# Natural loads and stores of the first layer's rows issued from the sync queue between adjacency loads

**Trace summary.** How to read it: one execution, slowest core, us unless ns; L and a number is a source line. 1 busy time by engine, 2 the same in 40 slices (tenths; PEclk the granted TensorE clock), 3 DMA queues, 4 the chain that set the end, 5 groups by cost and what they waited for, 6 DMA issues and landing times. The chain is left out here.

```text
span 2156.4 us, 31218 instructions
## 1 busy us (share of the span) xinstructions
PE 1319.4 (61%) x9864; PEld 736.6 (34%) x9864; DVE 1434.7 (67%) x4589; ACT 710.8 (33%) x1259; POOL 1297.3 (60%) x1317
## 2 busy tenths in 40 slices
PE   4665652344434433434048789989677598899972
PEld 2332321121212211212024455555344355555541
DVE  3587885866957957758686687665243377777555
ACT  6887855654553664654100000000111000000006
POOL 0016677777777677677677773772476275367302
PEclk8787876666766666656569899999799799999985
DMA  8999976787777767876121222321354131132104
GB/s 350 371 369 388 397 287 255 306 314 295 285 279 297 277 258 258 324 302 231 54 66 44 59 67 57 49 50 28 70 111 103 28 50 36 28 42 50 34 20 136
DMA packets 88555, 378.93 MB, mean 176 GB/s; under 512 B 38848, under 2 KB 57024, under 8 KB 80256
## 3 DMA queue, kind: packets, MB, share of 16 engines
q1 hardware_dynamic: 43840, 281.55, 33.0%
q0 software_dynamic: 44608, 96.29, 17.8%
HBM read 357.83 MB, written 19.92 MB: 175 GB/s over the span
## 5 line engine op out<-in xcount | busy, mean ns | idle before, releaser
L574 POOL DMA_INDIRECT sb_gathered<-in_x,sb_lists x696 | 708.9, 1019 | 247.8 <-issue 208.0
L473 ACT ACTIVATE sb_deg_junk<-sb_adj_rows,sb_deg_bias 128x1024 fp8e4<-128x1024 int32 x512 | 580.2, 1135 | 85.6 <-DMA sb_adj_rows<-in_adj 83.0
L430 PE MATMUL ps_bank<-sb_adj_rows,sb_row_pack 128*128 128x512 fp8e4 x1024 | 336.6, 498 | 393.9 <-DMA sb_adj_rows<-in_adj 258.7
L163 DVE TENSOR_SCALAR sb_adj_rows<-sb_adj_t_bits 128x384 uint16<-128x384 uint16 (+1 forms) x2048 | 387.4, 266 | 149.5 <-PE ps_bank L199 142.6
L199 PE MATMUL ps_bank<-sb_adj_rows,sb_feat_hi 128*128 128x384 f16 x2048 | 392.5, 335 | 120.1 <-DVE sb_adj_rows L163 98.1
L199 PE MATMUL ps_bank<-sb_adj_rows,sb_feat_lo 128*128 128x384 f16 x2048 | 387.1, 333 | 0.0
L430 PEld LDWEIGHTS ps_bank<-sb_adj_rows,sb_row_pack 128*128 128x128 bf16 x1024 | 117.2, 119 | 593.4 <-issue 540.9
L199 PEld LDWEIGHTS ps_bank<-sb_adj_rows,sb_feat_hi 128*128 (+1 forms) x2048 | 202.6, 100 | 272.1 <-issue 116.4
L199 PEld LDWEIGHTS ps_bank<-sb_adj_rows,sb_feat_lo 128*128 (+1 forms) x2048 | 205.0, 100 | 141.8 <-issue 15.2
L262 POOL DMA_INDIRECT sb_gathered<-hidden_product,sb_sum_at x174 | 180.5, 1038 | 67.0 <-issue 52.1
L262 POOL DMA_INDIRECT sb_gathered<-layer_out,sb_sum_at x174 | 174.6, 1004 | 60.3 <-issue 52.4
(11 more groups left out here) (149 smaller groups left out, 1284.0 us busy)
## 6 DMA issues: line engine op xcount, KB each, us to landing
sb_adj_rows<-in_adj SPq DMA_DIRECT2D x64, 4096.0 KB, 14.0
sb_gathered<-in_x,sb_lists POOLq DMA_INDIRECT x696, 6.2
sb_x1c<-layer_out SPq DMA_DIRECT2D x32, 256.0 KB, 3.0
sb_m_nat<-neighbour_max POOLq DMA_DIRECT2D x8, 512.0 KB
layer_out<-sb_m_nat POOLq DMA_DIRECT2D x8, 512.0 KB, 8.0
out<-sb_hid POOLq DMA_DIRECT2D x16, 256.0 KB, 2.8
sb_gathered<-layer_out,sb_sum_at POOLq DMA_INDIRECT x174, 2.7
sb_gathered<-hidden_product,sb_sum_at POOLq DMA_INDIRECT x174, 2.6
```

The source lines that it names most:

```text
L163: last = nc.vector.tensor_scalar(open_bits[buf][:, :, b, :], adj_t_bits[:, bass.ds(q * 2, 2), half * HWD:(half + 1) * HWD], shift[0], 0x40 ...
L430: last = nc.tensor.matmul(pw[t % WORD_BANKS], row_pack[:, k, :], by_word[:, k, :, 0], start=(k == 0), stop=(k == WB - 1))
L473: a(nc.scalar.activation(deg_junk[c % 2][:, :], adj_rows[t % 2][:, c * DP:(c + 1) * DP], ACT.Square, bias=deg_bias[:, :], accum_out=deg_pa ...
L574: pool.indirect_dma_start(gathered[:, G_AT[s] + k, :], None, x, bass.IndirectOffsetOnAxis(ap=lists[par][:, s, k:k + 1], axis=0), bounds_ch ...
```

**Old kernel.**

| what | before |
|---|---|
| median of 3 runs | 2165.38 us (2158.73 to 2172.03) |
| profiled execution: its time | 2157.96 us |
| profiled execution: its span | 2156.4 us |
| TensorE matmul busy | 1319.4 us (61%) |
| VectorE busy | 1434.7 us (67%) |
| ScalarE busy | 710.8 us (33%) |
| GpSimd busy | 1297.3 us (60%) |
| TensorE clock granted, mean | 0.79 of full speed |

**Computes.**

```python
m  = max over the neighbours j of row i of x[j]        # 0 where a row has no neighbour
x1 = layernorm(x + m)                                  # the first layer
h  = relu(x1 @ w_self_0.T + (adj @ x1) @ w_neigh_0.T)
y  = relu(h  @ w_self_1.T + (adj @ h ) @ w_neigh_1.T)
out = layernorm(x1 + y)
```

**Patch.**

`load_natural` and `store_x1` move from GpSimd's program to the sync queue's. In the sync program they stand in the loop over the adjacency loads of group `u`: the loads for group `u - 3` ahead of the adjacency load of tile 2, the store ahead of that of tile 6. The last three groups follow after all adjacency loads. Their waits are the same, now made by the sync queue. The waits of the other engines are unchanged.

```diff
+            NAT_AT = 2
+            STORE_AT = 6
...
             @block.sync
             def _(sync):
-                def group(u):
+                def load_natural(u):
+
+                    for i in range(MB):
+                        sync.wait_ge(max_stored[i], (u + 1) * (ST // MB) * 16)
+                        stand_apart(sync)
+
+                    after(sync, x1_stored, u * 16)
+                    stand_apart(sync)
+                    sync.dma_start(m_nat[:, :, :], group_rows(max_dram, u)).then_inc(nat_landed, 16)
+                    for half in range(2):
+                        sync.dma_start(x_nat[half], group_rows(x, u)[:, half * ST // 2:(half + 1) * ST // 2, :]).then_inc(nat_landed, 16)
+
+                def store_x1(u):
+                    sync.wait_ge(x1_ready, u + 1)
+                    stand_apart(sync)
+                    sync.dma_start(group_rows(x1_dram, u), m_nat[:, :, :]).then_inc(x1_stored, 16)
+
+                def group(u, normed):
                     for t in range(ST):
+                        if t == NAT_AT and normed is not None:
+                            load_natural(normed)
+                        if t == STORE_AT and normed is not None:
+                            store_x1(normed)
 
                         after(sync, words_t_ready, u * ST + t - 1)
                         after(sync, deg_ready, u * ST + t - 1)
                         sync.dma_start(adj_rows[t % 2][:, :], adj[bass.ds((u * ST + t) * P, P), :]).then_inc(adj_landed[t % 2], 16)
-                group(0)
-                if NG > 1:
-                    with sync.Fori(1, NG) as u:
-                        group(u)
+                for u in range(min(3, NG)):
+                    group(u, None)
+                if NG > 3:
+                    with sync.Fori(3, NG) as u:
+                        group(u, u - 3)
+                for u in range(max(0, NG - 3), NG):
+                    load_natural(u)
+                    store_x1(u)
...
-                def group(u, par, before, stored, following):
+                def group(u, par, before, following):
...
-                        if s == 0 and stored is not None:
-                            store_x1(stored)
-                        if s == 2 and before is not None:
-                            load_natural(before)
...
-                store_x1(NG - 2)
-                load_natural(NG - 1)
-                store_x1(NG - 1)
                 pool.wait_ge(x1_stored, NG * 16)
```

More of the change, by code:

```diff
@@ L523, in store_lists @@
                                                 record[:, t, :], None, bounds_check=N - 1, oob_is_err=False).then_inc(records_stored, 16)
[L525 to L540, removed]
                 def store_max(u, s, par):
@@ L602, in _ @@
                 copy_degrees(0, 0)
-                group(0, 0, None, None, True)
+                group(0, 0, None, True)
                 if NG > 2:
-                    group(1, 1, 0, None, True)
+                    group(1, 1, 0, True)
                     if NG > 4:
@@ L609, in _ @@
                                 u = pair * 2 + par
-                                group(u, par, u - 1, u - 2, True)
-                    group(NG - 2, 0, NG - 3, NG - 4, True)
-                group(NG - 1, 1, NG - 2, NG - 3 if NG > 2 else None, False)
+                                group(u, par, u - 1, True)
+                    group(NG - 2, 0, NG - 3, True)
+                group(NG - 1, 1, NG - 2, False)
                 for s in range(ST - 2, ST):
                     store_max(NG - 1, s, 1)
-                store_x1(NG - 2)
-                load_natural(NG - 1)
-                store_x1(NG - 1)
                 pool.wait_ge(x1_stored, NG * 16)
```

**Predicted.** The prediction took no single engine to set the pace in the adjacency loop, GpSimd still waiting for VectorE once a group. It summed 12 us gained and 13 lost to no change: 2166 us, 8 times in 10 between 2140 and 2192.

**Effect.** Change in run time: +2.0%.

The changed kernel took 2207.57 us (median; 2202.90 to 2207.83) where the kernel before, run beside it, took 2162.06 us: a ratio of 1.0198, 95% interval 1.0158 to 1.0238. It is slower, by about 45 us.

What follows compares the result with a forecast made beforehand.

Steps and rivals of the forecast that it cites:

- the natural loads ahead of tile 2 should be hidden, as VectorE is then still sorting: Sync queue ahead of tile 2's adjacency load: loads in natural order cost nothing, hidden behind VectorE's sorting.
- The hold at tile 6: Adjacency loop: tile 6's load, behind the store, starts over 20 us later, VectorE about 3 us late; 12 to 15 us lost.
- issues taken off GpSimd inside the adjacency loop bring almost nothing: Adjacency loop: 3.7 us a group of issues leave GpSimd, almost none credited, as its wait for VectorE only lengthens.
- The 10 to 12 us credited to the time after the loop: After the loop, where VectorE waits for GpSimd: two groups' issues, 7 us, plus a few us of load and store, gained.
- strongest rival, 2195 us: Tile 7 lands behind tile 6 unabsorbed, 6 us and more in five groups, no gain after loop; slower by over 1%: 0.22.

**Why the prediction was wrong.**

The main cause: the sync queue takes its instructions in order, so a wait put into it for the loads and the store also holds every adjacency load behind it. With those two waits added to the old kernel, and no transfer moved, it took 2210.99 us against 2161.21 (ratio 1.0223), as much as the whole change (1.0198); with all transfers on the sync queue but placed where the waits hold nothing it took 2155.79 us (0.9967).

The step that failed was "the natural loads ahead of tile 2 should be hidden, as VectorE is then still sorting". It looked at the consumer of the held adjacency rows, and there it was right: tile 2's rows were packed by 533.44 us and not needed before 563.56. It left out the wait in front of the loads, and what the held loads do to others once they are released. With the loads alone moved to the sync queue, ahead of tile 2's adjacency load, the kernel took 2190.05 us, ratio 1.0123: the largest term of the outcome, forecast as zero. The loads need the last stored maximum of the group three behind, and GpSimd stores that one only behind the gathers of the next group's first two lists, 36 of them. The trace of the kernel before already had both times (timeline: the first line the adjacency loads of tiles 2 and 3, the second the store of the last maximum):

```profile
613.97 10.26 SPq L402 DMA_DIRECT2D sb_adj_rows<-in_adj  x2
```

```profile
645.12 1.33 POOL L545 DMA_INDIRECT neighbour_max<-sb_near_max,sb_lists  x1 [0.30 <-issue]
```

Tile 2's load was issued at 613.97 and the store it would have to wait for at 645.12: a hold of over 30 us could be read off. After the change it was that long: tile 2's buffer was free at 479 us, and its load went at 512.19. The DMA engines were under 0.2 busy from 480 to 510 us and 0.95 to 0.99 from 510 to 538, when the held loads went out together. The gathers of the group's third list, which ended in that burst, kept VectorE waiting 18.5 to 19 us a group instead of 3.3 to 4.9. With the natural loads held still longer, until that list's maximum was taken, this wait fell from 19.21 to 5.43 us, but the next list's gathers met the burst instead (6.79 us) and the adjacency rows came late (8.83 us of waiting for ScalarE's root); the ratio to the kernel before was 1.0120 against 1.0123 with the shorter hold.

The hold at tile 6, where the store waits for the normalised rows, was forecast rightly in kind and roughly in size. The prediction put the load over 20 us later, VectorE's extraction 3 us later, and 12 to 15 us on the kernel; VectorE waited 3.64 us there in the group shown, and with the store alone moved the kernel took 2171.47 us, about 10 us more (4 to 14 by the interval of the ratio, 1.0019 to 1.0066). The loads alone and the store alone add up to 1.65% of the 1.98% lost; whether the rest is noise or comes of both holds in one group stays open.

That issues taken off GpSimd inside the adjacency loop bring almost nothing was right: with all of them off and nothing held, the five loop groups took 725.1 us against 726.3. The 10 to 12 us credited to the time after the loop are not shown. The changed kernel's profiled execution was 52.8 us behind when the last group's adjacency had been read and 44.9 at its end, but with the two waits alone, and no issue moved, 2.5 us came back as well (54.8 behind, then 52.3), and with all transfers moved and nothing held 0.3 us did (3.0, then 2.7). These are single executions; by the medians that last kernel gained 5.4 us in all.

The prediction's strongest rival, 2195 us, let tile 7 land behind tile 6 with nothing to absorb it, 6 us and more a group. The lateness came as it said: VectorE waited 30.6 us for tiles 6 and 7 in five groups, against 0.3 before. But it was absorbed in part, as the 10 us lost with the store alone show, so the rival had the right sign with the wrong carrier: the missing cost lay at tile 2. The range ended at 2192.

**What to carry to other kernels.**

Before a DMA moves to another engine's queue, compare two times in the trace: when its semaphores come true, and when the next instruction on that queue could go. If the first is later, everything behind it waits for the difference, whatever the transfer costs. A place a few instructions later can make the same move free: here the step from tile 2 to tile 4, and from before tile 6 to behind tile 7, turned 45 us lost into 5 us gained. Lengthening the hold did not help: it moved the collision to the next list's gathers. And a released backlog arrives as a burst: look at who else has transfers in flight at that moment.

**What the runs showed of the hardware.**

Loads issued by the sync queue slow the gathers that GpSimd issues at the same time. In the changed kernel, while the adjacency loads were held (480 to 507 us, DMA engines under 0.2 busy), a gather landed 2.5 us after its issue, by the median of those whose landing the trace gives. In the burst that followed, with adjacency loads and natural loads at 365 to 389 GB/s, a list whose last gather was issued at 521.86 us was complete only for a maximum begun at 537.87, some 16 us later. With the burst held until that list was done, its wait fell from 19.21 to 5.43 us, and the next list waited 6.79 us in its place. The Trainium skill, "Trainium Kernel Development and Optimization", section Key Constraints, says that DMAs issued from the Sync, Scalar and GpSimd queues all run on the same 16 DMA engines and interleave, and that issuing from several engines saves only the sequencer's issue time. These traces agree with both halves: the waits just given, and the 0.33% that was all the move was worth where it held nothing.
